# Graph layers with dense adjacency: weighted rows of the later attention passes and the second bias on GpSimd instead of VectorE

**Profile.** One profiled execution on the slowest core, in us unless ns is written; L12 is line 12 of the kernel. 1 busy time (PEld: TensorE's weight loads), 2 busy tenths in 40 slices (PEclk: granted clock), 3 DMA queues, 4 the chain that ended last, 5 costly groups with the idle time before them and its releaser, 6 DMA issues. The chain is left out here.

```text
span 1010.7 us, 9258 instructions
## 1 busy us (share of the span) xinstructions
PE 962.5 (95%) x2491; PEld 455.4 (45%) x2492; DVE 742.2 (73%) x1321; ACT 485.5 (48%) x756; POOL 193.0 (19%) x194
## 2 busy tenths in 40 slices
PE   4888999999999999999999999999999999999993
PEld 3333344444644444444655454444444444444541
DVE  4977777765657434428788677888779998988977
ACT  3244433221200000000098769777776888978774
POOL 0322233233159000005600001000000101010013
PEclk9899999999999999999999999999999999999997
DMA  9999999999399999992322222323223232323211
GB/s 363 415 418 418 418 416 417 415 416 392 146 359 395 381 379 381 378 379 123 112 74 74 93 73 72 95 62 105 62 63 92 85 105 85 103 68 100 84 52 42
DMA packets 71377, 220.08 MB, mean 218 GB/s; under 512 B 5350, under 2 KB 44838, under 8 KB 61222
## 3 DMA queue, kind: packets, MB, share of 16 engines
q1 hardware_dynamic: 67360, 205.87, 53.9%
q10 hardware_dynamic: 3974, 13.73, 3.4%
HBM read 199.63 MB, written 19.96 MB: 217 GB/s over the span
## 5 line engine op out<-in xcount | busy, mean ns | idle before, releaser
L1493 PE MATMUL ps<-T,Yw 128*128 128x512 f32 x1024 | 444.3, 593 | 0.7 <-DVE T L1140 0.6
L1493 PE MATMUL ps<-colbuf,stat 128*128 128x512 f32 x800 | 349.2, 595 | 0.0
L1166 DVE SCALAR_TENSOR_TENSOR T<-T,mring 128x2048 f32<-128x2048 f32 x125 | 286.0, 2288 | 63.3 <-ACT T L678 62.4
L678 ACT ACTIVATE T<-Rrow,small,ratio 128x1024 f32<-128x1024 f32 x250 | 294.8, 1232 | 62.7 <-PE ps L1493 62.4
L1493 PEld LDWEIGHTS ps<-T,Yw 128*128 128x128 f32 x1024 | 194.2, 190 | 237.1 <-issue 229.6
L1493 PEld LDWEIGHTS ps<-colbuf,stat 128*128 128x128 f32 x800 | 152.5, 191 | 191.1 <-issue 191.1
L597 ACT ACTIVATE W<-W 128x1024 f32<-128x1024 f32 (+13 forms) x57 | 61.6, 1081 | 63.4 <-DMA W<-in_adj 62.6
L615 ACT ACTIVATE stat<-xw_g 128x128 f32 x20 | 6.2, 309 | 158.8 <-PE ps L1493 152.2
L539 POOL TENSOR_SCALAR rs<-sumsq 128x4 f32<-128x4 f32 x14 | 14.8, 1056 | 323.2 <-ACT squares L725 323.2
L994 DVE TENSOR_SCALAR mtile<-colbuf 128x4096 uint8<-128x4096 f32 x28 | 66.7, 2384 | 13.0 <-DMA mask<-mtile 11.7
L485 POOL PARTITION_ALL_REDUCE Rrow<-W x32 | 36.1, 1128 | 163.9 <-DVE W L888 139.3
(11 more groups left out here) (202 smaller groups left out, 705.4 us busy)
## 6 DMA issues: line engine op xcount, KB each, us to landing
colbuf<-in_adjT SPq DMA_DIRECT2D x48, 1024.0 KB, 15.7
colbuf<-in_adjT SPq DMA_DIRECT2D x24, 2048.0 KB, 10.3
mring<-mask SPq DMA_DIRECT2D x128, 256.0 KB, 2.7
mask<-mtile ACTq DMA_DIRECT2D x26, 512.0 KB, 10.1
colbuf<-in_adjT SPq DMA_DIRECT2D x16, 768.0 KB, 15.2
W<-in_adjT SPq DMA_DIRECT2D x4, 2048.0 KB, 10.5
W<-in_adj SPq DMA_DIRECT2D x12, 512.0 KB, 12.3
Rrow<-s_src SPq DMA_DIRECT2D x9, 512.0 KB, 4.1
```

What stands on the lines that cost most here:

```text
L678: last = act.activation(T[:, c % TS, j, :], Rrow[:, g % 2, :], ACT.Relu, scale=ratio[:, c * JB + j:c * JB + j + 1], bias=small[:, 8:9])
L1166: v.scalar_tensor_tensor(out=tile, in0=tile, scalar=1.0, in1=mring[:, c % TS, :, :].rearrange("p b n -> p (b n)"), op0=ALU.add, op1=ALU.mu ...
L1493: return pe.matmul(*args, skip_group_check=True, **kw)
```

**Timings so far.**

| what | value |
|---|---|
| median of 3 runs | 1014.25 us (1013.65 to 1015.14) |
| the profiled execution | 1012.49 us, span 1010.7 us |
| busy share PE / DVE / ACT / POOL | 95% / 73% / 48% / 19% |
| mean granted TensorE clock | 0.985 of full speed |
| `weigh` (L1156) on VectorE | 64 instructions, median 341 ns |
| `add_bias` (L1251) on VectorE | 14 instructions, median 683 ns |
| window 800 to 850 us | PE busy 50.00, DVE 45.84, ACT 43.96, POOL 5.68 us |
| window 950 to 1011 us | PE busy 42.84, DVE 48.53, ACT 38.28, POOL 15.44 us |

**Task.**

```python
def _gcn_norm_dense(adj):
    A = adj + jnp.eye(n, dtype=adj.dtype)
    deg = A.sum(axis=1)
    d = jnp.where(deg > 0, jax.lax.rsqrt(deg), 0.0)
    return d[:, None] * A * d[None, :]
# L0
An = _gcn_norm_dense(adj)
h = jax.nn.relu(An @ (x @ W1) + b1)
x = _layernorm(x + An @ (h @ W2) + b2)
# L1, K = 2 heads
x_norm = _ln(x, g1, b1)
mask = (adj > 0) | jnp.eye(n, dtype=bool)
for i in range(K):
    h = x_norm @ ff0_w[i].T
    e = jax.nn.leaky_relu((h @ attn_w[i, :c])[:, None] + (h @ attn_w[i, c:])[None, :])
    e = jnp.where(mask, e, NEG)
    att = _ln(jax.nn.softmax(e, axis=1) @ h + x, g2, b2)
    h_next = h_next + jax.nn.elu(att @ ff1_w[i].T) / K
x = _layernorm(x + h_next)
```

**Patch.**

`weigh` of the passes after the first and `add_bias` go from VectorE's program to GpSimd's. There a bias is four instructions of 128x128 in place of one of 128x512. In a later pass GpSimd makes the weighted rows of chunks 0 to 9 ahead of the scale of the output rows, and those of chunks 10 to 15 behind it. The bias for the last part of the phase before the last is in GpSimd's loop as well, and leaves VectorE's ending. The first pass keeps its `weigh` on VectorE.

```diff
@@ gpsimd @@
+            def weigh_later(q, c):
+                pool.wait_ge(weigh_step, at_turn(q * 2 + 2))
+                pool.wait_ge(chunk_done, at_turn(q * (G * NC) + (c + 1 + TS - NC)))
+                pool.sem_inc(pool_gate, 1)
+                for b in range(c * JB, (c + 1) * JB):
+                    last = pool.tensor_scalar(Yw[:, b, :], x1[:, b, :], r2w[:, b:b + 1], weight[:, b:b + 1],
+                                              ALU.mult, ALU.add)
+                last.then_inc(yw_ready, 1)
+
+            def add_bias(m, h, part):
+                u = m * 2 + part
+                pool.wait_ge(y_scaled, at_turn(u + 1))
+                pool.sem_inc(pool_gate, 1)
+                for i in range(part * BPG, (part + 1) * BPG):
+                    y = mix[:, i, bass.ds(1 - h, 1), :].rearrange("p o c -> p (o c)")
+                    last = pool.tensor_tensor(y, y, y_bias[:, bass.ds(h, 1), :].rearrange("p o c -> p (o c)"), ALU.add)
+                last.then_inc(y_ready, 1)
+
             for g in range(1, G):
                 for part in range(2):
                     row_scale(g - 1, part)
+                    add_bias(g - 1, 0, part)
             more = more_passes(pool)
             with pool.Fori(0, more * 2 + 1) as turn:
                 q = Count(turn, 1, 1)
+                for c in range(10):
+                    weigh_later(q, c)
                 for g in range(G):
                     final_scale(q * G + (g - G))
+                    if g == 0:
+                        for c in range(10, NC):
+                            weigh_later(q, c)
                     for part in range(2):
                         row_scale(q * G + (g - 1), part)
+                        add_bias(q * G + (g - 1), (turn >= more) if g >= 1 else (turn > more), part)
@@ vector @@
             def weigh(q, c):
-                if not isinstance(q, int):
-                    v.wait_ge(chunk_done, at_turn(q * (G * NC) + (c + 1 + TS - NC)))
@@
-            def add_bias(m, h, part):
-                u = m * 2 + part
-                v.wait_ge(y_scaled, at_turn(u + 1))
-                v.sem_inc(dve_gate, 1)
-                y = mixed_half(part, 1 - h)
-                v.tensor_tensor(y, y, head_slice(y_bias, h).unsqueeze(1).broadcast_to([P, BPG, C]), ALU.add).then_inc(y_ready, 1)
@@ ending(s, ...) @@
-                if s in (13, 17):
-                    add_bias(m, h, (s - 13) // 4)
@@ the loop over later passes @@
                 weigh_weights(q)
-                weigh(q, 0)
                 for g in range(G):
                     for c in range(NC):
                         mask(q, g, c)
-                        if g == 0 and c + 1 < NC:
-                            weigh(q, c + 1)
@@ after the loop @@
             final_stats(previous, 1, G - 2, 0)
-            add_bias(previous, 1, 1)
```

**After the run.** New time over old: 1.0051, so slower.

The changed kernel takes 1020.49 us (median of 4 runs, 1018.25 to 1022.0) against 1014.69 us of the kernel before (4 runs): ratio 1.0051, 95% interval 1.0036 to 1.0067. It is slower by half a per cent. The profiled execution took 1018.25 us, its span is 1016.2 us.

The account below looks back on a forecast made before the run. TensorE was taken to bound the kernel, its matmuls almost without a gap in the attention passes. Terms -2 + 5 + 1.5 + 2 = +6.5 us gave 1020.5 us, range 1015 to 1029 us.

Parts of the forecast that it names:

- the chain: Second pass's start: ScalarE's scaled rows at 750.3, then bias, rows and handover give 754.5; TensorE wants rows at 752.6.
- VectorE's relief wins back the gap of 2.36 us, -2 us: Before the fold at 779.07: taking weighted rows and biases from VectorE wins back TensorE's one gap; -2 us.
- The first weighted rows come 5 us late: Second pass's start: first rows stand behind a bias waiting for ScalarE, one or two masks in the way; +5 us.
- Even with GpSimd undisturbed the rows would be 2 us late, and masks in the way make it 5: Second pass's start: order alone costs +2 us; GpSimd held off during one or two VectorE masks makes it +5 us.
- A row costs 0.5 to 0.6 us and a bias of four instructions 2.5 to 3 us by themselves: GpSimd's instruction times, priced by its wide instructions: a chunk's two rows 1.1 us, a four-instruction bias 2.5 to 3 us.
- Later chunks wait too, +1.5 us: Later chunks of the second pass: two rows in 3.4 us beside a 2.3 us mask may wait; +1.5 us.
- The end costs +2 us: Last phase: GpSimd's bias takes 2.5 to 3 us against VectorE's 0.69; exponential, elu and sums follow in order; +2 us.

**Why the prediction was right.**

Forecast were 1020.5 us and slower with a chance of 0.81; measured were 1020.49 us, 0.51% slower than before. The main cause: at the start of the second pass TensorE sat idle for 6.45 us, and then worked for 5.8 us at half clock, because GpSimd made the first weighted rows behind a bias that waits for ScalarE, and VectorE's mask instructions held up both the bias and the rows. Each half of the change alone costs little: with the rows alone on GpSimd the stretch from the first pass's last fold to the end takes 2.5 us less than before, with the bias alone 0.6 us more (less than the 0.8 us by which single traces scatter), with both 5.2 us more. The direction and the chain were foreseen. That the number agrees so closely is luck: the four runs spread from 1018.25 to 1022.0 us, and the misses in the terms cancel.

- *VectorE's relief wins back the gap of 2.36 us, -2 us.* The mechanism is right, the size too small: the gap went, and with it 3.3 us at a granted clock of 0.50 (1.2 GHz) behind it, worth 1.7 us. It was -4.0 us. The relief comes from the rows: with them alone on GpSimd the gap is gone too, with the bias alone a gap of 2.5 us stays.
- *The first weighted rows come 5 us late.* The chain was as forecast: scaled rows of ScalarE, the bias, then the rows, with TensorE through with its half chunks at 752.94 us and back at work at 759.39 us. The term was sized too small: 6.45 us of idle, and another 2.9 us from 5.8 us at half clock. With the gap filled by 14 matmuls of no use the clock stayed at 1.00 and the stretch shrank by 2.4 us, while the rows came as late as ever. The forecast left the clock out of both gaps.
- *Even with GpSimd undisturbed the rows would be 2 us late, and masks in the way make it 5.* That GpSimd is held off while a mask runs is right; it was read from one small instruction that ended with a mask. The undisturbed part was too large and the masks' part too small. With three masks made thin the four bias instructions took 3.08 us instead of 5.15, and the idle was 1.92 us instead of 6.45. About 4.5 us of the idle come from these three masks, and about 1.4 us of the rest from the one mask that stayed full, which leaves about 0.5 us (an estimate) for the order by itself. This is what the Trainium skill states in "SBUF — State Buffer", under "Who interferes with whom": VectorE and GpSimd share a port pair, and a VectorE instruction with two inputs in SBUF blocks a GpSimd instruction that reads SBUF until it is over. By that rule the mask, with `T` and the mask bytes as inputs, must block the bias and the rows; the trace agrees, a row taking 0.45 us alone and 2.48 us beside a mask of 2.54 us.
- *A row costs 0.5 to 0.6 us and a bias of four instructions 2.5 to 3 us by themselves.* Too high. These were read from means of GpSimd's wide instructions, which held waits: the 128x512 tensor_tensor had a mean of 2.49 us but a shortest time of 1.26 us. A row takes 0.45 us alone, and the four biases took 1.69 us at the end, where no mask runs.
- *Later chunks wait too, +1.5 us.* No such wait in the changed kernel: behind the long idle the four slots of `T` were full, ScalarE waited for TensorE, and VectorE stood still for 6.98 us before the mask of 768.45, while GpSimd made rows at 0.45 us each and got far ahead. The worry was sound all the same: with four rows made ahead of the bias, the first gap went and chunks 2 and 3 waited 4.2 us instead, for rows that masks held for 4.59 and 5.88 us.
- *The end costs +2 us.* Too large: +0.3 us between the two traces, and about 1 us on average over eight traces. The bias took 1.0 us longer, not 2 us, and the last sums started 1.04 us later behind TensorE's restart. In the trace of the kernel before, the end was itself longer, by a small GpSimd instruction that took 1.25 us instead of 0.70.

Terms as measured in the two traces: +9.35 - 4.0 + 0 + 0.3 us, and -0.2 us for a short wait for a mask near the end that the prediction didn't count, together +5.5 us, against +5.2 us measured. What stays open is the best order: a kernel with the rows spread between VectorE and GpSimd, or with the bias left on VectorE and the row scale ahead of the last rows, wasn't tried.

**What to carry to other kernels.**

Work that moves to GpSimd joins one queue: look for the first instruction that waits for another engine, and for what now stands behind it. Price GpSimd's instructions by their shortest time in the trace plus, for each one that begins beside a long two-input VectorE instruction, the rest of that instruction and of those that follow it without a gap; an engine that is busy for a quarter of the time can still be late. A gap in TensorE's work is dearer than its length when the granted clock falls behind it, so read the clock's window after the gap before summing.

**What the runs showed of the hardware.**

- A GpSimd instruction that is held isn't next in line: when VectorE issues a second mask right behind the first, GpSimd waits for both (4.59 us for 0.45 us of work, at 787.79 us in the changed kernel, and again at 759.07 us with four rows ahead of the bias). In the latter kernel a row at 765.01 us waited 5.88 us, for two masks and the instruction between them.
- It also goes the other way: VectorE's small `capped` instruction, 0.22 us in the kernel before, took 1.25 us beside GpSimd's bias when that was one 128x512 instruction, which had begun first; the two ended together (752.55 and 752.52 us). The Trainium skill has this in "SBUF — State Buffer", "Who interferes with whom": issue order decides who blocks. The trace agrees.
- Two idle times of about the same length, 2.36 us in the kernel before and 2.30 us with the rows alone on GpSimd, were followed by 3.3 us at a granted clock of 0.50 and by no drop at all (1.00 from 805.74 to 811 us). A shorter one of 1.92 us, with the masks thinned, was followed by a drop (0.50 from 757.5 to 760.5 us). The length of the idle time alone didn't decide it in these traces.
